# Decoder layer: self-attention scores from two fp32r parts in 48 rows and two row groups, in place of three bf16 parts in 96 rows

**Profiler page.** The page is one execution under the profiler, slowest core; times in us unless marked ns, Lnnn a source line. Parts: engine busy times, 40 slices in busy tenths (PEclk is TensorE's granted clock), DMA queues, the critical chain, the costliest instruction groups (busy, mean ns, idle before and its releaser), DMA issues.

```text
span 1156.8 us, 30267 instructions
## 1 busy us (share of the span) xinstructions
PE 1063.4 (92%) x8920; PEld 880.1 (76%) x8920; DVE 824.7 (71%) x3306; ACT 758.9 (66%) x2712; POOL 227.9 (20%) x294
## 2 busy tenths in 40 slices
PE   3478999999999999999999999999999999999984
PEld 3367788887878878787887878788787878787763
DVE  4545677787777768777776867777687777778484
ACT  3457667676766758676676767667676766767460
POOL 2020203031211303121130312113031211302111
PEclk9699999999999999999999999999999999999997
DMA  8761706033070603307070430707043070600000
GB/s 250 87 78 24 101 2 83 29 60 53 14 95 1 82 28 56 54 14 95 1 82 28 62 49 14 95 1 82 28 58 52 14 96 1 89 12 1 10 10 10
DMA packets 95444, 57.93 MB, mean 50 GB/s; under 512 B 5873, under 2 KB 94193, under 8 KB 95345
## 3 DMA queue, kind: packets, MB, share of 16 engines
q1 hardware_dynamic: 94912, 56.92, 32.8%
q10 hardware_dynamic: 432, 0.01, 0.0%
HBM read 40.13 MB, written 16.78 MB: 49 GB/s over the span
## 4 chain that ended last, share of the span: by engine, by line
PE 77%; DVE 9%; issue 7%; ACT 3%; DMA 1%; SPq 1%; DVEq 1%; POOL 0%; POOLq 0%; ACTq 0%
PE proj_bank L873 15%; PE out_bank L1039 12%; PE probsT_bank L1007 12%; PE proj_bank L881 10%; PE proj_bank L971 10%; PE score_bank L996 8%; DVE probsT L776 3%; PE proj_bank L888 3%; PE proj_bank L927 3%; PE score_bank L989 2%; DVE masked L738 2%; ACT probs L588 1%; PE proj_bank L865 1%; DMA k_st<-parts_dram 1%; DVE y2T L770 1%
## 5 line engine op out<-in xcount | busy, mean ns | idle before, releaser
L588 ACT ACTIVATE probs<-masked,neg_max 128x128 f32<-128x128 f32 (+1 forms) x1024 | 456.9, 451 | 277.6 <-DVE neg_max L738 277.2
L776 DVE COPY probsT<-probsT_bank 128x384 f32<-128x384 f32 x512 | 258.6, 547 | 34.2 <-PE probsT_bank L1007 34.0
L738 DVE CUSTOM_DVE_ANT_0 masked<-score_bank,alibi 128x128 f32<-128x128 f32 (+1 forms) x512 | 155.6, 354 | 111.5 <-PE score_bank L996 89.7
L738 DVE CUSTOM_DVE_ANT_0 masked<-score_bank,mask 128x128 f32<-128x128 f32 (+1 forms) x512 | 153.8, 353 | 105.2 <-PE score_bank L989 65.9
L1007 PE MATMUL probsT_bank<-ident,probs 128*128 128x128 f32 x1536 | 218.6, 278 | 5.0 <-ACT probs L588 3.8
L1007 PEld LDWEIGHTS probsT_bank<-ident,probs 128*128 128x128 f32 x1536 | 174.3, 141 | 33.5 <-issue 14.5
L588 ACT ACTIVATION_READ_ACCUMULATOR probs<-masked,neg_max 128x1 f32 x1024 | 197.3, 193 | 0.0
L1039 PE MATMUL out_bank<-probsT,v 128*32 128x256 f32 (+3 forms) x2048 | 148.6, 335 | 18.4 <-DVE probsT L776 18.2
L1039 PEld LDWEIGHTS out_bank<-probsT,v 128*32 128x32 f32 (+1 forms) x2048 | 95.6, 124 | 75.3 <-issue 34.7
L441 POOL COPY recip<-recip_h 128x512 f32<-128x512 f32 x80 | 49.0, 612 | 430.4 <-DVE recip_h L757 422.1
L971 PE MATMUL proj_bank<-wo_s,y2T 128*128 128x256 f32 x512 | 120.2, 379 | 0.7 <-ACT recip L536 0.7
(11 more groups left out here) (111 smaller groups left out, 1888.0 us busy)
## 6 DMA issues: line engine op xcount, KB each, us to landing
parts_dram<-parts SPq DMA_DIRECT2D x32, 384.0 KB, 3.3
q_st<-parts_dram SPq DMA_DIRECT2D x96, 128.0 KB, 5.7
k_st<-parts_dram SPq DMA_DIRECT2D x96, 128.0 KB, 9.6
x_in<-in_x SPq DMA_DIRECT2D x16, 256.0 KB, 2.8
c_in<-in_ctx SPq DMA_DIRECT2D x16, 256.0 KB, 2.9
out<-y_out SPq DMA_DIRECT2D x16, 256.0 KB, 2.2
k<-in_wk SPq DMA_DIRECT2D x1, 1024.0 KB, 9.4
v<-in_wv SPq DMA_DIRECT2D x1, 1024.0 KB, 11.4
```

The source lines that it names most:

```text
L588: done = nc.scalar.activation(probs[:, t % HEAD_SLOTS, lo:hi], masked[:, t % 2, lo:hi], ACT.Exp, bias=neg_max[:, t % 2, q:q + 1], scale=-1 ...
L738: done = nc.vector.tensor_tensor_reduce(out=masked[:, t % 2, lo:hi], in0=score_bank[t % 2][:, lo:hi], in1=(mask1 if kind == 1 else alibi[: ...
L776: nc.vector.tensor_copy(probsT[:, copy_slot(t)], probsT_bank[t % 2][:, 0:SC]).then_inc(turned_copied, 1)
```

**Old kernel.**

| what | value |
| --- | --- |
| median of 3 runs | 1153.6 us (1152.09 to 1154.85) |
| the profiled execution's own time | 1158.56 us |
| its span in the trace | 1156.8 us |
| TensorE matmul (PE) busy | 1063.4 us, 92% |
| VectorE (DVE) busy | 824.7 us, 71% |
| ScalarE (ACT) busy | 758.9 us, 66% |
| GpSimd (POOL) busy | 227.9 us, 20% |
| mean granted TensorE clock | 0.981 |

**Computes.**

```python
qkv = x @ W_attn + b_attn
q, k, v = jnp.split(qkv, 3, axis=2)          # each to [B, H, T, 16]
q = _rope_as_in_source(q)
k = _rope_as_in_source(k)
att = jnp.einsum('bhqd,bhkd->bhqk', q, k) * (1.0 / math.sqrt(hd))
att = jnp.where(causal[None, None, :, :], att, -jnp.inf)
att = jax.nn.softmax(att, axis=-1)
y = jnp.einsum('bhqk,bhkd->bhqd', att, v)
...
x = _layernorm(x + _L0_attn_ref(x, ...), axis=-1)
x = _layernorm(x + _L0_xattn_ref(x, ctx_1024, ...), axis=-1)
x = _layernorm(x + _L0_ffn_ref(x, ...), axis=-1)
```

**Modification.** q and k are kept as two fp32r parts, high and low, in place of three bf16 parts. ScalarE writes the high part from PSUM with the bias; VectorE writes the low part from PSUM (bank plus bias minus high) and then releases the bank. GpSimd's four subtractions and ScalarE's two copies a sequence are gone. The stacks have three slots of 16 rows in fp32r. The even head of a pair lies in rows 0 to 47, the odd one in rows 64 to 111, and the pair is scored as the cross-attention's is: query block by query block, the two heads in turn, each in its own row group. Twelve loads a sequence remain, 128 KB each as before; the store has 512 KB where it had 384 KB for each of q and k.

```diff
-SLOTS = 6
+SLOTS = 3
-Q_PARTS = (0, 0, 0, 1, 1, 2)
-K_PARTS = (0, 1, 2, 0, 1, 0)
+Q_PARTS = (0, 1, 0)
+K_PARTS = (0, 0, 1)
+SPLIT = ("xT", "qq", "kk", "ctxT", "x1T")
-MIDDLE_STEPS = (14, 16)
...
-        qk1 = sb("qk1", [P, 4, T])
-        parts = sb("parts", [P, 2, 3, KC, T], bf16)
-        q_st = sb("q_st", [SLOTS * D1, H, T], bf16)
-        k_st = sb("k_st", [SLOTS * D1, H, T], bf16)
+        parts = sb("parts", [P, 2, 2, KC, T], f32r)
+
+        q_st = sb("q_st", [D2 + SLOTS * D1, H // 2, T], f32r)
+        k_st = sb("k_st", [D2 + SLOTS * D1, H // 2, T], f32r)
...
                     for n in range(2):
-                        wait_alone(sp, parts_ready, PARTS * b + 3 * n + 3)
+                        wait_taken(sp, i, ("qq", "kk")[n])
...
                         for s in range(SLOTS):
-                            sp.dma_start(
-                                st[s * D1:(s + 1) * D1],
-                                parts_dram[n, order[s]].rearrange("c (h d) t -> d (c h) t", d=D1),
-                            ).then_inc(stacks_loaded, 16)
+                            of_heads = parts_dram[n, order[s]].rearrange("c (p e d) t -> e d (c p) t", e=2, d=D1)
+                            for e in range(2):
+                                r = D2 * e + s * D1
+                                sp.dma_start(st[r:r + D1].bitcast(f32), of_heads[e]).then_inc(stacks_loaded, 16)
...
-            def high_less(n, b):
...
-            def middle_less(n, b):
...
-                    for dst in (qk1[:, c0:c0 + KC], parts[:, n, 0]):
-                        for c in range(KC):
-                            done = nc.scalar.activation(dst[:, c], pb[:, c * T:(c + 1) * T], ACT.Identity,
-                                                        bias=bqk_r[:, c0 + c:c0 + c + 1])
-                    done.then_inc(taken, 1)
+                    for c in range(KC):
+                        done = nc.scalar.activation(parts[:, n, 0, c], pb[:, c * T:(c + 1) * T], ACT.Identity,
+                                                    bias=bqk_r[:, c0 + c:c0 + c + 1])
+                    done.then_inc(parts_high, 1)
...
-                        nc.scalar.copy(parts[:, n, 1], qk1[:, cs]).then_inc(parts_ready, 1)
...
+                elif what in ("qq", "kk"):
+                    m = 0 if what == "qq" else 1
+                    dve.wait_ge(parts_high, 2 * (i + 1) + m + 1)
+                    for c in range(KC):
+                        done = nc.vector.scalar_tensor_tensor(
+                            parts[:, m, 1, c], halves[:, c], bqk_r[:, KC * m + c:KC * m + c + 1],
+                            parts[:, m, 0, c].bitcast(f32), ALU.add, ALU.subtract)
+                    done.then_inc(taken, 1)
...
-                    for what in ([u for u in units_at(i, t - 1) if u in ("xT", "ctxT", "x1T")]
-                                 + [u for u in units_at(i, t) if u not in ("xT", "ctxT", "x1T")]):
+                    for what in ([u for u in units_at(i, t - 1) if u in SPLIT]
+                                 + [u for u in units_at(i, t) if u not in SPLIT]):
...
-                blocks = ((0, P), (P, SC))
-                if kind == 1:
+                q_of, k_of, rows = (q_st, k_st, SLOTS * D1) if kind == 1 else (q2, k2, D2)
+                for q, (lo, hi) in enumerate(((0, P), (P, SC))):
                     for e in range(2):
-                        for q, (lo, hi) in enumerate(blocks):
-                            done = nc.tensor.matmul(score_bank[e][:, lo:hi], q_st[:, h + e, q * P:(q + 1) * P],
-                                                    k_st[:, h + e, 0:hi - lo], start=True, stop=True)
-                        done.then_inc(scores_ready, 1)
-                else:
...
+                        r = D2 * e
+                        done = nc.tensor.matmul(score_bank[e][:, lo:hi], q_of[r:r + rows, h // 2, q * P:(q + 1) * P],
+                                                k_of[r:r + rows, h // 2, 0:hi - lo], start=True, stop=True)
+                        if q == 1:
+                            done.then_inc(scores_ready, 1)
```

More of the change, by code:

```diff
@@ L268, in build @@
         wf_b = probs[:, 0, 0:KC * C // 2].bitcast(bf16).rearrange("p (k c) -> p k c", k=KC)
-        parts_dram = nc.dram_tensor("parts_dram", (2, 3, KC, P, T), bf16, kind="Internal").ap()
+        parts_dram = nc.dram_tensor("parts_dram", (2, 2, KC, P, T), f32, kind="Internal").ap()
         score_bank = [bank(f"score_bank{n}") for n in range(2)]
@@ L292, in build @@
         c_loaded = sem("c_loaded")
-        parts_ready = sem("parts_ready")
+        parts_high = sem("parts_high")
         parts_stored = [sem(f"parts_stored_{n}") for n in "qk"]
@@ L329, in build @@
         SETUP = FIRST_SETUP + H + 2 + 3 + 2
-        STACK_LOADS = 2 * SLOTS
-        PARTS = 6
+        STACK_LOADS = 4 * SLOTS
         LN_VECTOR = 5
@@ L393, in body @@
                     for n in range(2):
-                        wait_alone(sp, parts_ready, PARTS * b + 3 * n + 3)
+                        wait_taken(sp, i, ("qq", "kk")[n])
                         if there(i):
-                            wait_alone(sp, stacks_loaded, 16 * SLOTS * 2 * b)
+                            wait_alone(sp, stacks_loaded, 16 * STACK_LOADS * b)
                         sp.dma_start(parts_dram[n].rearrange("l c p t -> p (l c) t"),
-                                     parts[:, n].rearrange("p l c t -> p (l c) t")).then_inc(parts_stored[n], 16)
+                                     parts[:, n].bitcast(f32).rearrange("p l c t -> p (l c) t")).then_inc(parts_stored[n], 16)
                     for n, (st, order) in enumerate(((q_st, Q_PARTS), (k_st, K_PARTS))):
@@ L482, in body @@
                                                 ALU.add).then_inc(resid2_ready, 1)
[L483 to L491, removed]
                     if there(i) and t == 26:
```

**Effect.** Slower: a run takes 2.4% more time than it did.

The changed kernel takes 1182.39 us (1181.07 to 1183.21) against 1154.22 us (1152.09 to 1155.92) for the kernel before: a ratio of 1.0244 with a 95% interval of 1.0224 to 1.0264, or 28 us slower. The forecast was 1162 us with a range that ended at 1181 us. The direction came out as forecast, the size (28 us) at more than three times the likeliest case (8 us), and just outside the range.

A forecast was written before the change was run, and what follows sets the result against it. The prediction took TensorE to bound the kernel where the change acts (busy 34.8 of 37.0 us) and summed 1153.6 + 14 + 7 - 8 = 1166.6 us as a mean; likeliest 1162 us, range 1145 to 1181 us.

The forecast's parts named there:

- the price of a pair: TensorE, self-attention pair: 0.33 us for the new four products plus 0.1 to 0.15 us behind them, 0.12 us more a pair.
- the pair itself: Four score products of a self-attention pair on TensorE: 0.33 us, as before; two heads run at once, but 4-byte weights load.
- slow stream: fp32r score products of 128 columns at plain fp32 pace: 0.15 us more a pair, +18 us; 4 in 10, +7 us.
- the way into and out of row groups: Around a score pair on TensorE: loads no longer hidden, 0.2 us or more in cross-attention; 0.1 to 0.15 us entered behind.
- the cross-attention rows: Profile rows of existing row-grouped products: 0.86 us for twice as many instructions; projection behind 1.60 us, ahead 1.39 us.
- 120 pairs: Of 128 self-attention pairs, those in bodies where TensorE is full; at 0.12 us more each, +14 us.
- The start: Before the first scores: parts ready near 24.2 us instead of 28.9 us, half the load packets; 8 us off, once.
- ScalarE, GpSimd and VectorE: Work taken from ScalarE and GpSimd, four new VectorE operations: nearly free; a projection bank's release may move a few tenths.

**Why the prediction had the direction right and the size wrong.**

**The main cause.** The kernel is 28 us slower mainly because each self-attention pair costs TensorE 0.30 us more in a stretch where TensorE has no slack. Over fourteen full bodies that makes 25 us; falls of the granted clock add about 6 us, and the shorter start takes off 5 us. Two causes add up in the 0.30 us, as the four corners show (score pair plus the projection of twelve matmuls behind it, from the chains of waits):

| | whole array, 96 rows | two row groups, 48 rows each |
| --- | --- | --- |
| bf16 | 0.33 to 0.35 + 1.40 = 1.73 to 1.75 us (before) | 0.27 + 1.60 = 1.87 us |
| fp32r | 0.46 + 1.41 = 1.87 us | 0.43 + 1.60 = 2.03 us (after) |

Row groups cost 0.12 to 0.16 us a pair net, and fp32r operands as much. Over a whole body at full clock the two are not alike: row groups alone make it 0.6 us longer (67.0 to 67.6 us), fp32r with the new preparation 1.25 us (68.3 us), both 1.9 us (68.9 us). With fp32r but no row groups the kernel took 1166.8 us (1.0114 times the time before); with row groups but bf16, and only half the bytes to load, 1157.2 us (1.0029); with both, 1182.4 us.

**The step that failed** is the price of a pair. The prediction let the four new products take 0.33 us as before and added 0.10 to 0.15 us behind them, 0.12 us more a pair. Measured were 0.10 us more in the pair itself and 0.20 us behind it, 0.30 us in all. The direction followed from a cause that is there. The likeliest time of 1162 us does not: the prediction's terms without its slow stream give 1153.6 + 14 - 8 = 1159.6 us, and nothing in it makes the difference.

**Row groups: right in kind, too small.** The prediction saw from the cross-attention that weight loads stop hiding on the way into and out of row groups, and put 0.1 to 0.15 us on the way out. It is 0.20 us: a projection of twelve matmuls takes 1.60 us behind a row-grouped pair and 1.40 us behind a transpose or behind a pair over the whole array, in bf16 and fp32r alike. The mechanism shows in when the loads begin. Timelines of TensorE's loads (PEld) and matmuls (PE), before the change:

```profile
431.59 0.48 PEld L989 LDWEIGHTS score_bank<-k_st,q_st 96*128 96x128 bf16 x4
432.03 1.60 PEld L971 LDWEIGHTS proj_bank<-wo_s,y2T 128*128 128x128 f32 x8
```

```profile
431.81 0.50 PE L989 MATMUL score_bank<-k_st,q_st 96*128 96x128 bf16 x4
432.14 0.81 PE L971 MATMUL proj_bank<-wo_s,y2T 128*128 128x256 f32 x3
```

Each load starts 0.22 and 0.11 us ahead of its matmul, under the work before. After the change:

```profile
434.94 0.30 PEld L966 LDWEIGHTS score_bank<-k_st,q_st 48*128 48x128 f32 x4 [0.33 <-issue]
435.37 1.59 PEld L948 LDWEIGHTS proj_bank<-wo_s,y2T 128*128 128x128 f32 x8
```

```profile
434.94 0.50 PE L966 MATMUL score_bank<-k_st,q_st 48*128 48x128 f32 x4
435.37 0.92 PE L948 MATMUL proj_bank<-wo_s,y2T 128*128 128x256 f32 x3
```

The loads begin when the first matmul is recorded, on the way in and on the way out, and no load runs for 0.33 us before the pair. The 0.20 us are about the length of one load of the projection (188 to 190 ns), which fits a load that starts only after the pair; the traces do not part this from another kind of wait at the border. The Trainium skill, "TensorEngine Tiling (Array Packing)", Key Properties, says "Mode switching requires drain"; this trace agrees, with the 0.20 us behind the pair.

The prediction read 1.60 against 1.39 us off the cross-attention rows, 0.21 us, and then entered half of it. Taking the row as it stood would have given 0.20 us.

**The pair itself: the missed term.** The prediction let the new four products take 0.33 us as before, on the grounds that two heads stream at once. They take 0.43 us. Streaming at once does help, but only by 0.03 to 0.08 us (0.33 or 0.35 to 0.27 us in bf16, 0.46 to 0.43 us in fp32r), and the order of the products inside the pair changes nothing (1181.6 us head by head). What fp32r adds is the weight load. Cutting a third of the streamed columns left the whole-array fp32r kernel at 1166.3 us in one run, and pair and projection together at 1.87 us; in row groups it took 0.06 us off the pair, which still took 0.37 us. Lines of the fp32r kernel without row groups, and of the kernel before, from 300 to 900 us (busy, mean ns):

```profile
L966 PEld LDWEIGHTS score_bank<-k_st,q_st 96*128 96x128 f32 x276 | 37.5, 191 | 11.4 <-DVE neg_max L715 10.6
```

```profile
L989 PEld LDWEIGHTS score_bank<-k_st,q_st 96*128 96x128 bf16 x280 | 22.3, 97 | 14.7 <-DVE neg_max L738 10.4
```

One load takes 191 ns in fp32r and 97 ns in bf16. Neighbouring loads overlap in the records, so that four of 191 ns fit into the pair's 0.46 us. Both lengths could have been had from the kernel before, whose fp32r projections load the same 128 columns in 188 ns.

The Trainium skill, "TensorE: Matmul & The Clock Gate", LDWEIGHTS, gives columns/1.2 ns; an estimate from that page is 107 ns for 128 columns, 0.43 us for four. The trace of the fp32r pair without row groups is near it, with 0.46 us; a single load's record is longer, 191 ns, and in row groups four loads took only 0.37 us once columns were cut. The Trainium skill, "TensorE: Matmul & The Clock Gate", Weight-path perf modes, says that non-fp32 weights of 128 columns load fast, about twice by measurement. The bf16 loads agree, with 97 ns against 191 ns; the fp32r loads show no such gain, and their 191 ns are near the 186 ns of the cross-attention's plain fp32 loads.

**The slow stream of 128 columns did not happen.** The prediction gave 4 chances in 10 to fp32r of 128 columns running at the pace of plain fp32, worth 0.15 us a pair. Without row groups a pair took 0.46 us, and cutting columns from 256 to 128 made nothing longer. With it the prediction's sum would have come near the result (1159.6 + 18 = 1177.6 us), but for a reason that is not there.

**How many pairs bear it.** The prediction charged 120 pairs. A body's self-attention half grew by 1.76 us (32.64 to 34.40 us), which is as much as six pairs at 0.30 us, not eight. Measured from one score pair's start to the next, the first and the sixth stretch did not grow at all. In both TensorE also waits for VectorE (0.84 and 0.57 us before, 0.72 and 0.47 us after), and part of the loss goes there. Over some fourteen full bodies that makes 25 us, or 84 pairs.

**The clock.** The prediction had no term for it. In the profiled executions the granted clock fell to 0.50 once in four of the thirteen bodies of the loop after the change (70.3 to 70.7 us each instead of 68.9) and in two of thirteen before (68.8 instead of 67.0): 3 us more. With 5 us off at the start the sum of bodies, clock and start is 23 us, which is what the two profiled spans differ by (1156.8 and 1180.3 us). The medians differ by 28 us, because the profiled execution before took 1158.56 us, 4.3 us over its median. Most of that is clock too: it was granted 0.981, while nine other executions of the same kernel were granted 0.982 to 0.986 (median 0.984) and took 1153.7 us; all executions of the changed kernel were granted 0.978 or 0.979. The missing share of the clock times the span is, as an estimate, 22 us in the profiled execution before, 18 us in the usual one and 25 us after the change. So 25 us from the pairs, 6 to 7 us from the clock and 5 us off at the start make 26 to 27 of the 28 us. Why the clock falls more often stays open. Three profiled kernels with both fp32r and row groups show four, three and three falls in the loop, and three with only one of the two parts show none, none and one; the kernel before, with neither, shows two.

**The start.** The prediction took off 8 us; the first score pair came 5.7 us sooner (46.9 to 41.2 us). The store was issued at 21.2 us, where GpSimd's last part had been ready at 28.9 us. But that store took 6.6 us to land, and twelve issues at 0.47 us each and a last load of 8.2 us (11.6 us before) stayed.

**ScalarE, GpSimd and VectorE.** Expected to be nearly free, and they were: in the fp32r kernel without row groups, which has the new preparation, a body is 1.25 us longer and the pairs account for 1.0 us of that. The other 0.2 us a body is TensorE waiting for VectorE to release a projection bank (2.0 us in nine bodies). In the changed kernel that wait is 0.03 us a body.

**What to carry to other kernels.**

Where TensorE is full, count weight loads before columns: the products of 128 by 128 or 256 here were paced by their loads once the operands had 4 bytes (0.46 against 0.33 us for four), and then fewer slots and two heads at once buy little. Before small products are put into row groups between full-array work, price the border from a place in the same kernel where that already happens, and enter the whole difference; here it was 0.20 us on the way out against 0.03 to 0.08 us saved by streaming together. Work taken off engines with slack is worth nothing in the loop, however much it is: 104 us of ScalarE and GpSimd made no body shorter. It paid once, at the start, where the first scores had waited for GpSimd. When two kernels are compared, look at the granted clock of all their executions and not of the profiled ones alone: here about 6 of the 28 us lay in it.

**What the runs showed of the hardware.**

- A row-grouped set of four matmuls makes a projection right behind it about 0.20 us longer, in bf16 and in fp32r (1.60 against 1.40 us, 1.92 against 1.73 us).
- A load of 128 columns takes 191 ns in fp32r and 97 ns in bf16. In the whole-array fp32r kernel 768 or 512 streamed columns a pair take the same time (1.87 us with the projection behind), and the load of 48 rows takes as long as that of 96 (186 and 191 ns).
- The granted clock fell after the short idle stretch of TensorE near the start of the self-attention heads in some bodies, and not in others with the same stretch. In the changed kernel TensorE was busy for 0.66 of 2 us (490 to 492 us), and the clock then fell from 1.00 (2.4 GHz) to 0.50 (1.2 GHz) and came back:

```profile
core 0: us, PE busy (x) PEld busy (x) DVE busy (x) ACT busy (x) POOL busy (x), PEclk, DMA share, GB/s
490.00:492.00 2.00, 0.66 (x6) 0.47 (x8) 1.71 (x8) 2.00 (x9) 0.61 (x1) 1.00 0.01 4
492.00:494.00 2.00, 2.00 (x19) 1.41 (x18) 0.90 (x6) 2.00 (x9) 0.00 (x0) 0.76 0.00 0
494.00:496.00 2.00, 2.00 (x11) 1.67 (x11) 1.11 (x2) 1.01 (x6) 0.00 (x0) 0.50 0.00 0
496.00:498.00 2.00, 2.00 (x16) 1.80 (x17) 1.22 (x9) 1.05 (x4) 0.00 (x0) 0.89 0.00 0
```

One such fall made a body 1.4 to 1.8 us longer.
